# Expert blocks of 128 rows in place of 256 in a gated attention kernel

## What was changed

The block becomes 128 rows. The number of blocks follows, 16384 / 128 + 8 = 136, and with it the row count of the list: 136 x 128 = 17408, before 72 x 256 = 18432. Every per-block buffer halves, the numbers of buffers stay (8 for input, 4 for weights and results). `BS`, the number of 128-row pieces of a block, goes from 2 to 1. The clears become 34 transfers, 2 in each of the first 17 groups, and the 128 scatters are spread over the last 47 groups instead of 55. The two copies that read a whole bank of 512 columns now read 256.

```diff
-BLK = 256
+BLK = 128
 NBLK = B * S // BLK + E
...
     CLEARS = NBLK * BLK // (4 * P)
-    CLEAR_GROUPS = 9
+    CLEAR_GROUPS = 17
     CLEARED = CLEARS // CLEAR_GROUPS
...
-            nc.scalar.activation(g_sb[:, r].rearrange("p s d -> p (s d)"), ps_g[n % 2][:],
+            nc.scalar.activation(g_sb[:, r].rearrange("p s d -> p (s d)"), ps_g[n % 2][:, 0:BS * D],
                                  ACT.Silu).then_inc(gated, 1)
...
-            nc.vector.tensor_copy(xsT[:, n % 2].rearrange("p c t -> p (c t)"), ps_x[n % 2][:]).then_inc(xsT_ready, 1)
+            nc.vector.tensor_copy(xsT[:, n % 2].rearrange("p c t -> p (c t)"), ps_x[n % 2][:, 0:DC * BLK]).then_inc(xsT_ready, 1)
```

## The computation

```python
xn = _layernorm(x)
s = _L0_attn_ref(xn, W_q, W_k, W_v, W_o)          # causal softmax attention, 16 heads
# the expert part
logits = jnp.einsum('bsd,ed->bse', x, w_router)    # x is xn here
indices = jnp.argmax(softmax(logits), axis=-1)
onehot = one_hot(indices, 8)
h = jnp.einsum('bsd,ehd->bseh', x, w_fc)           # 256 -> 128, per expert
h = jnp.where(h >= 0, h, 0.5 * h)
h = h * h
out = jnp.einsum('bseh,edh,bse->bsd', h, w_proj, onehot)   # 128 -> 256
g = _silu(out)
x = x + s * g
```

## The kernel as it stood

| what | value |
| --- | --- |
| median of 3 runs | 2348.82 us |
| the profiled execution | 2351.56 us, span 2349.8 us, granted clock 0.982 |
| busy share, TensorE / VectorE / ScalarE / GpSimd | 95% / 87% / 74% / 42% |
| expert blocks, first transpose to last contraction | 1995.6 to about 2158.7 us |
| 2002 to 2158 us, TensorE / VectorE / ScalarE / GpSimd busy | 154.3 / 97.4 / 92.3 / 45.5 us of 156 |
| DMA in that stretch | 0.90 busy, 301 GB/s |
| last routing steps on VectorE whose size follows the number of blocks (L513, L517, L532, L536) | 0.68, 0.69, 0.75, 0.74 us |

### Its profile

How to read it: one execution, slowest core, us unless ns; L and a number is a source line. 1 busy time by engine, 2 the same in 40 slices (tenths; PEclk the granted TensorE clock), 3 DMA queues, 4 the chain that set the end, 5 groups by cost and what they waited for, 6 DMA issues and landing times. The chain is left out here.

```text
span 2349.8 us, 87014 instructions
## 1 busy us (share of the span) xinstructions
PE 2236.8 (95%) x34349; PEld 1249.3 (53%) x34349; DVE 2040.2 (87%) x5711; ACT 1728.0 (74%) x4127; POOL 975.9 (42%) x1126
## 2 busy tenths in 40 slices
PE   7999994999999999999999999999999998999897
PEld 6777772444444444444444444444444443887665
DVE  7999989899999999999999999999999995674666
ACT  6777772788888888888888888888888887554000
POOL 6999996121232322323223233232332323323676
PEclk9999996899999999999999999999999999999999
DMA  6989986555544443443444434344343432897997
GB/s 212 290 292 302 305 269 195 169 169 198 178 130 123 122 139 106 138 126 119 144 140 136 128 114 139 113 129 135 114 136 117 122 111 72 277 322 248 320 364 247
DMA packets 258536, 423.54 MB, mean 180 GB/s; under 512 B 34256, under 2 KB 168656, under 8 KB 258000
## 3 DMA queue, kind: packets, MB, share of 16 engines
q1 hardware_dynamic: 226928, 361.34, 48.4%
q0 software_dynamic: 12288, 33.57, 4.1%
q10 hardware_dynamic: 18912, 23.07, 3.2%
HBM read 226.50 MB, written 189.79 MB: 177 GB/s over the span
## 5 line engine op out<-in xcount | busy, mean ns | idle before, releaser
L934 DVE CUSTOM_DVE_ANT_0 dump<-ps_rows,mask 128x384 bf16<-128x384 f32 (+7 forms) x2048 | 1462.7, 754 | 107.4 <-issue 94.2
L909 ACT ACTIVATE probs<-ps_cols 128x512 f32<-128x512 f32 (+3 forms) x3072 | 1312.9, 499 | 213.9 <-PE ps_cols L1047 201.8
L1047 PE MATMUL ps_cols<-q_st,k_st 99*32 99x512 bf16 (+3 forms) x12288 | 880.8, 328 | 5.7 <-DMA q_st<-max_T 2.8
L994 PE MATMUL ps_rows<-k_st,q_st 96*32 96x384 bf16 (+3 forms) x12288 | 823.0, 330 | 15.4 <-DVE row_max L934 7.6
L881 POOL TENSOR_SCALAR_AFFINE_SELECT probs<-probs 128x512 f32<-128x512 f32 x512 | 324.8, 634 | 1104.1 <-ACT probs L909 1104.1
L1023 PE MATMUL ps_ctx<-probs,v_st 128*32 128x512 f32 (+3 forms) x6144 | 630.4, 485 | 0.9 <-POOL probs L881 0.8
L1047 PEld LDWEIGHTS ps_cols<-q_st,k_st 99*32 99x32 bf16 x12288 | 316.6, 95 | 401.7 <-ACT probs L909 259.7
L994 PEld LDWEIGHTS ps_rows<-k_st,q_st 96*32 96x32 bf16 x12288 | 280.9, 95 | 376.3 <-DVE row_max L934 285.1
L1023 PEld LDWEIGHTS ps_ctx<-probs,v_st 128*32 128x32 f32 x6144 | 166.1, 110 | 57.5 <-POOL probs L881 2.4
L934 DVE DVE_READ_ACCUMULATOR2_ANT row_max<- 128x1 f32 x2048 | 171.0, 83 | 0.1
L1205 POOL DMA_INDIRECT gate<-g_dram,slot x128 | 127.9, 999 | 61.7 <-issue 33.5
(11 more groups left out here) (115 smaller groups left out, 2207.8 us busy)
## 6 DMA issues: line engine op xcount, KB each, us to landing
parts_dram<-parts SPq DMA_DIRECT2D x64, 768.0 KB, 4.2
q_st<-parts_dram SPq DMA_DIRECT2D x384, 128.0 KB
k_st<-parts_dram SPq DMA_DIRECT2D x384, 128.0 KB
ctx_dram<-ctx_raw SPq DMA_DIRECT2D x128, 256.0 KB, 3.8
xs_dram<-zeros SPq DMA_DIRECT2D x36, 512.0 KB, 4.8
xs_sb<-xs_dram SPq DMA_DIRECT2D x72, 256.0 KB, 4.9
g_dram<-g_sb SPq DMA_DIRECT2D x72, 256.0 KB, 4.4
v_dram<-v_sb SPq DMA_DIRECT2D x32, 544.0 KB, 4.9
```

What stands on the lines that cost most here:

```text
L909: nc.scalar.activation(probs[:, k % PB, h, 0:w], ps_cols[(GH * k + h) % CB][:, 0:w], ACT.Exp).then_inc(exp_done, 1)
L934: nc.vector.tensor_tensor_reduce(out=dump[:, done % 2, 0:n], in0=ps_rows[:, 512 * bank:512 * bank + n], in1=mask[:, S - n:S], scale=1.0, s ...
L994: mm = nc.tensor.matmul(ps_rows[a:a + VW, 512 * (bank + c):512 * (bank + c) + w], q_st[r][0:KS, i // IB, q0 + a:q0 + a + VW], k_st[r][0:KS ...
L1047: mm = nc.tensor.matmul(ps_cols[(GH * k + h) % CB][a:a + VW, 0:w], k_st[r][:, j // IB, k0 + a:k0 + a + VW], q_st[r][:, c, h * 512 + q0 - 5 ...
```

## A guess before measuring

The prediction took the ScalarE loop, 1.25 us a block, to bound the expert stage. Loop 14, store waits 11, reciprocals 3 and routing 2 summed to 30 us more, giving 2379 us, range 2357 to 2404.

## On the chip

Change in run time: +1.9%.

The kernel with 128-row blocks takes 2392.53 us (median of 8 runs, 2389.99 to 2397.2) against 2348.69 us of the kernel before (8 runs, 2346.41 to 2351.98): a ratio of 1.0187, with a 95% interval of 1.0176 to 1.0198. It is slower by 44 us. The profiled executions differ by the same amount, 2394.1 - 2349.8 = 44.3 us of span.

What follows compares the result with a forecast made beforehand.

Steps and rivals of the forecast that it cites:

- a loop through ScalarE: Expert stage: contraction, gate, square, next contraction take 2.0 us of the 2.16 us period; their fixed parts don't halve.
- The size of that loop, 1.25 us: Expert stage, 128 rows: 0.63 + 0.28 + 0.30 + 0.04 us a block; 136 blocks take 170 us, 14 us more than before.
- the term of 0.63 us: Expert stage, 128 rows: estimated time from the contraction's start to its gate, 1.06 us at 256 rows.
- The other terms: Rest of the ScalarE loop: 0.28 us from gate to square, 0.30 for the square, 0.04 of signals.
- The prediction read 2.0 us: Expert stage, 256 rows: contraction at 32.37, next possible at about 34.37, so 2.0 us of the 2.16 us period.
- the forecast +14: Expert stage: 136 blocks at 1.25 us are 170 us, 14 us more than before.
- Waits for the four result buffers: Gate stores landing in 4.6 us against 5.0 us less the issue: 0.2 us on each of 56 context-load blocks, 11 us.
- 3 us for the reciprocals on VectorE: Expert stage: reciprocals of 0.94 us beside VectorE's two block operations no longer fit in a period, costing 3 us.
- 1 to 2 us for routing: Routing: its longer operations add 1 to 2 us.
- The rival: Expert stage: ScalarE's loop overlaps better, TensorE keeps 1.09 us a block, about 2343 us; faster was given 0.06.

## Review

### Why the prediction was right in direction and near in size

The prediction was 2379 us with 2357 to 2404 as the range, and slower as the likely side; the kernel took 2392.5 us against 2348.7. The main cause of the loss is that the time of one block is set by a loop of dependent steps with fixed parts, which does not halve with the block. At 256 rows a block took 2.166 us, set by TensorE's work; at 128 rows it takes 1.372 us where half would be 1.08. Over all gate intervals (a gate is the SiLU of one block, so there are 135 intervals for 136 blocks) that is 135 x 1.372 - 71 x 2.166 = 31.4 us of the 44.3 us between the two traces.

- **That TensorE would lose the pace to a loop through ScalarE: right.** ScalarE works in the order halve, gate of the block before, square. The gate (the SiLU) needs the contraction (the second product), the square waits behind the gate, and the next contraction needs the square. With the square put ahead of the gate and nothing else changed, the period fell from 1.37 to 1.20 us and the kernel took 2381.1 us, while the same edit in the 256-row kernel left 2346.7 against 2349.8 us.
- **The size of that loop, 1.25 us, was too small.** The step that failed is the term of 0.63 us from the contraction's start to the gate; it measured 0.73. The other terms were 0.28 and 0.30 as estimated, and 0.06 in place of 0.04. The missing 0.10 is the load of the contraction's stationary operand. That operand is the square's result, so in a kernel where the contraction waits for it the load cannot run ahead: the contraction's two instructions hold TensorE for 0.53 us before the next transposes start, where the rate before gave 0.43. The trace of before had this sign where the contraction had to wait for the square, as at the end of the stage:

```profile
2155.67 1.13 PE L1346 MATMUL ps_t<-w_sb,hidden 128*128 128x256 f32 x4
...
2156.84 0.60 ACT L1230 ACTIVATE g_sb<-ps_t 128x512 f32<-128x512 f32 x1 [0.88 <-PE ps_t L1346]
2157.33 0.41 ACT L1223 ACTIVATE hidden<-leaky 128x256 f32<-128x256 f32 x1
2157.79 0.73 PEld L1346 LDWEIGHTS ps_t<-w_sb,hidden 128*128 128x128 f32 x4 [1.39 <-ACT hidden L1223]
2157.79 1.13 PE L1346 MATMUL ps_t<-w_sb,hidden 128*128 128x256 f32 x4 [0.99 <-ACT hidden L1223]
```

The row has 1.13 us and not 1.03, the gate starts 1.17 us after the contraction and not 1.06, and the loop closes in 2157.79 - 2155.67 = 2.12 us. The prediction read 2.0 us for it from blocks in which the load ran ahead; in truth the loop stood only 0.05 us below TensorE's 2.17. At 128 rows the load's 0.10 us and the signals' 0.02 over 136 blocks are 16 us, nearly all of the way from the forecast +14 to the measured +31 us.
- **Waits for the four result buffers, put at 11 us: the size was close, the distribution was not, so the agreement is in part luck.** It was taken as 0.2 us on each of 56 blocks, at a period of 1.25 us. In fact most blocks waited for nothing; 12 gates waited, one of them 5.9 us behind the 1 MB load of the softmax sums. What the gate intervals hold beyond the period grew by 10.6 us. With 8 result buffers in place of 4 it fell from 11.4 to 5.0 us (2388.2 us), with 16 input buffers in place of 8 as well to 3.8 us (2387.4 us).
- **3 us for the reciprocals on VectorE: wrong.** With them the gates still came every 1.37 us. A block's two operations of 0.36 and 0.29 us and the reciprocal of 0.94 add up to 1.59 by their lengths, but their rows overlap at the ends: run without a gap, the three repeat every 1.33 us (a reading of the trace with the square first), which is under 1.37. Only with the square first, when the period was 1.20 us, did they show, as intervals of 1.33 us.
- **1 to 2 us for routing: too low.** The four operations whose size follows the number of blocks grew from 2.86 to 4.99 us, attention's first VectorE operation started 2.95 us later, and the expert stage 4.4 us later. Five other kernels with 128-row blocks (other order, more buffers, or both) entered that stage between 1998.5 and 2000.8 us, the two with 256 rows at 1995.6 and 1996.0. What happens between routing and the stage's start (1.5 us in this trace) has no run of its own.
- **A smaller first block, not in the prediction, gives back 2.2 us** between the first transposes and the first gate.
- **The rival, that TensorE would keep 1.09 us a block, did not hold in any kernel.** With the square first the period was 1.20 us. There every second contraction still waits for the square of its own block and pays its exposed load (0.53 us to the next transposes), while the others have 0.44. A longer loop is closed over two blocks: contraction to transposes 0.53, to the expansion (the first product) 0.22, to its end and the halving 0.65, to the leaky step 0.31, to the square 0.32, and to the contraction 0.36, in all 2.39 us, twice 1.20. This sum was read from a trace and has no run of its own. It leaves 135 x 1.20 = 162 us against 153.8, so even without the gate's loop the smaller block loses 8 us, 5.6% fewer rows notwithstanding. The best of the 128-row kernels, with the square first, 16 input and 8 result buffers, took 2372.2 us.

The page alone would mislead here. TensorE's row reads 95% in both kernels, since the modelled ends of its short instructions bridge the gaps: from 2155 to 2195 us it is 39.73 of 40 us busy after the change, while its starts show 0.53 + 0.22 + 0.45 = 1.20 us of work, load included, in a period of 1.37.

One of the parts that didn't halve lies between a contraction's last columns and its use: the gate starts 0.20 us after the next transposes do, at 256 rows (1.06 - 0.86) as at 128 (0.73 - 0.53), with the signal to ScalarE in it. Of this, the profile's rows give 0.17 us to TensorE (1.03 - 0.86 and 0.70 - 0.53), but the ends of its rows are modelled. The Trainium skill, page "TensorE: Matmul & The Clock Gate", section "Single matmul latency", states for a single bf16 matmul a constant of about 166 ns at the full clock beside the columns' own time. The traces, in fp32 at a granted clock of 1.00, are in line with it, as far as 0.20 us with a signal can show.

### What to carry to other kernels

Before a block of a software pipeline is halved, write down every loop of waits that closes over one block and split each step into the part that follows the size and the part that doesn't; the engine that sets the pace now (here 2.17 us) may stand just above a loop (here 2.12 us) that won't shrink with it. Read the loop's steps where they are waited for: a step that overlaps other work elsewhere is shorter there. An operand that is made just in time as the stationary side of a matmul adds its load to such a loop. Rings of buffers are counted in time, not in buffers: at half the period the same number of buffers, and the same lead in blocks for a load that others wait for, cover half the latency. Lengthening only one ring can move the wait to the next consumer of the same queue: with the square first, 8 result buffers in place of 4 left 19 us of waits as before, now for block loads.

### What the runs showed of the hardware

- The load of the stationary operand costs 0.10 us when the matmul has to wait for that operand, and nothing when it can run ahead: contraction to next transposes 0.53 us against 0.43 at 128 rows, and 0.97 (2025.76 to 2026.73) against 0.86 in the kernel before.
- The halved transfers used the DMA engines less well. From 2040 to 2140 us the kernel before moved this, most of it in 2 KB pieces:

```profile
DMA packets 19672, 33.31 MB, mean 333 GB/s; under 512 B 1931, under 2 KB 5003, under 8 KB 19660
...
q1 hardware_dynamic: 19660, 33.17, 98.6%
```

That is 333 GB/s with SyncE's queue 0.986 busy, or 338 at full; after the change, with 23180 of 25755 packets under 2 KB, 264 at 0.876, or 301. In the five other kernels with 128-row blocks it is 305 to 313. The Trainium skill, page "DMA: Bandwidth & Descriptors", section "Why small descriptors are slow (HBM only)", gives each packet a fixed cost of about 3 cycles beside 32 bytes a cycle. From that I estimate a loss of 4.3% in going from 2 KB to 1 KB (64 of 67 cycles against 32 of 35); the traces show 7 to 11%. So more than that cost seems to be at work; what it is, or how far the mix of loads and stores differs, is not settled.
- The store of a result block landed in 3.5 us for 128 KB beside the loads of attention's results and of x, and in 1.8 us (2150 to 2200 us) once those were over. The 1 MB load of the sums took 8.7 us, and from 2013 to 2026 us, around it, a store took 5.9 us and a block load 6.1 at the median.
